# A graph-and-recurrence kernel: the graph step's orders changed, and x of the first five output pairs added on TensorE

## What was changed

In a graph step TensorE turns the run ends (`turn_ends`) ahead of the first group of `add_up`, and the expansion to edges (`expand`) comes ahead of the last group (ahead of the last two in `finale`). VectorE takes `weights` of the next unit ahead of `shrink_sum` and `grow_sum`; in `finale` `grow_sum` comes ahead of the last unit's messages, and a `fin_norm` ahead of the last `shrink_sum` and `grow_sum`. A factor of -2^-13 goes from an instruction of VectorE into the copy by ScalarE that follows. In the output stage, x of pairs 0 to 4 is put into the pair's PSUM bank by a matmul with the identity (`add_x`), three of them in `check` ahead of the agreement's matmul, two after the logits; ScalarE copies the sums of these five pairs out of PSUM, between its scalings. The first logits come after the agreement's matmul instead of ahead of it.

```diff
@@ -642,14 +642,14 @@
                 def fin_turned(j):
                     act.wait_ge(yT_psum, j + 2)
                     act.wait_ge(proj_psum, 2 * j + 2)
-                    act.activation(yT[:, :, :], yT_p, ACT.Copy).then_inc(yT_ready, 1)
+                    act.activation(yT[:, :, :], yT_p, ACT.Copy, scale=-2.0 ** -13).then_inc(yT_ready, 1)
 
                 def end_turned(j, slot):
 
                     act.wait_ge(yT_psum, j + 2)
                     act.sem_inc(waited, 1)
                     act.wait_ge(proj_psum, 2 * j)
-                    act.activation(yT_end[slot][:, :, :], yT_end_p, ACT.Copy).then_inc(yT_ready, 1)
+                    act.activation(yT_end[slot][:, :, :], yT_end_p, ACT.Copy, scale=-2.0 ** -13).then_inc(yT_ready, 1)
 
                 def fin_projected(j, half):
                     w = unit(act, 2, j, NW - 1)
@@ -837,16 +837,16 @@
 
                 def step(i, m, k):
                     turn_logits(i + 1, m + 1)
+                    turn_ends(i + 1, m + 1)
                     add_up(i, m, 0)
-                    turn_ends(i + 1, m + 1)
-                    add_up(i, m, 1)
                     tile_maxima(i + 1, m + 1)
+                    index(i + 3, m + 3, k, True)
                     if m > 0:
                         fin_turn(i - 1)
+                    add_up(i, m, 1)
                     add_up(i, m, 2)
-                    index(i + 3, m + 3, k, True)
+                    expand(i + 1, m + 1)
                     add_up(i, m, 3)
-                    expand(i + 1, m + 1)
                     if m > 0:
                         fin_project(i - 1, 0)
                     spread(i + 2, m + 2)
@@ -871,12 +871,12 @@
                 def finale(i, m, k):
                     u = i + 1
                     turn_logits(u, m + 1)
+                    turn_ends(u, m + 1)
                     add_up(i, m, 0)
-                    turn_ends(u, m + 1)
+                    tile_maxima(u, m + 1)
                     add_up(i, m, 1)
-                    tile_maxima(u, m + 1)
+                    expand(u, m + 1)
                     add_up(i, m, 2)
-                    expand(u, m + 1)
                     add_up(i, m, 3)
                     for g in range(GROUPS):
                         add_up(u, m + 1, g, True)
@@ -1092,7 +1092,7 @@
 
                 def fin_sum(j, slot):
 
-                    chain = stepper(fin_step, 13, j)
+                    chain = stepper(fin_step, 12, j)
                     total = done_acc[:, slot, :].rearrange("p (h r) -> p h r", h=HEADS)
                     xr = xf[:, slot, :].rearrange("p (h r) -> p h r", h=HEADS)
                     one = slice(slot, slot + 1)
@@ -1111,15 +1111,17 @@
 
                     chain(dve.tensor_copy(lnvar[:, one], var[:, one].bitcast(I32)))
                     chain(dve.tensor_scalar(rstd[:, one].bitcast(I32), lnvar[:, one], -0.5, 1597463007.0, ALU.mult, ALU.add))
-                    for c in (-3.0, -12.0, -768.0):
+                    for c in (-3.0, -12.0):
                         chain(dve.tensor_scalar(t2[:, one], rstd[:, one], rstd[:, one], var[:, one], ALU.mult, ALU.mult))
                         chain(dve.scalar_tensor_tensor(out=rstd[:, one], in0=t2[:, one], scalar=c, in1=rstd[:, one],
                                                        op0=ALU.add, op1=ALU.mult))
-                    dve.tensor_scalar(rstd[:, one], rstd[:, one], -2.0 ** -13, None, ALU.mult).then_inc(rstd_ready, 1)
+                    chain(dve.tensor_scalar(t2[:, one], rstd[:, one], rstd[:, one], var[:, one], ALU.mult, ALU.mult))
+                    dve.scalar_tensor_tensor(out=rstd[:, one], in0=t2[:, one], scalar=-768.0, in1=rstd[:, one],
+                                             op0=ALU.add, op1=ALU.mult).then_inc(rstd_ready, 1)
 
                 def fin_two(j):
 
-                    chain = stepper(fin_step, 26, 0, 13 * j)
+                    chain = stepper(fin_step, 24, 0, 12 * j)
                     total = done_acc[:, 0:2, :].rearrange("p b (h r) -> p b h r", h=HEADS)
                     xr = xf[:, 0:2, :].rearrange("p b (h r) -> p b h r", h=HEADS)
                     two = slice(0, 2)
@@ -1143,10 +1145,13 @@
                     for c in (-3.0, -12.0, -768.0):
                         chain(dve.tensor_tensor(t2[:, two], rstd[:, two], rstd[:, two], ALU.mult))
                         chain(dve.tensor_tensor(t2[:, two], t2[:, two], var[:, two], ALU.mult))
-                        chain(dve.scalar_tensor_tensor(out=rstd[:, two], in0=t2[:, two], scalar=c, in1=rstd[:, two],
-                                                       op0=ALU.add, op1=ALU.mult))
-                    dve.tensor_scalar(rstd[:, two], rstd[:, two], -2.0 ** -13, None, ALU.mult).then_inc(rstd_ready, 2)
-                    dve.sem_inc(fin_step, 26 - chain.count())
+                        root = dve.scalar_tensor_tensor(out=rstd[:, two], in0=t2[:, two], scalar=c, in1=rstd[:, two],
+                                                        op0=ALU.add, op1=ALU.mult)
+                        if c == -768.0:
+                            root.then_inc(rstd_ready, 2)
+                        else:
+                            chain(root)
+                    dve.sem_inc(fin_step, 24 - chain.count())
 
                 def fin_norm(j, slot):
                     dve.wait_ge(rstd_ready, j + 1)
@@ -1168,9 +1173,9 @@
                     index(i + 3, m + 3)
                     spread(i + 2, m + 2, k)
                     run_ends(i + 2, m + 2, k)
+                    weights(i + 1, m + 1)
                     shrink_sum(i, m, k)
                     grow_sum(i, m)
-                    weights(i + 1, m + 1)
                     if finish:
                         fin_sum(i, m % 2)
 
@@ -1188,14 +1193,14 @@
                     node_maxima(u, m + 1, k)
                     shrink_sum(i, m, k)
                     weights(u, m + 1)
+                    grow_sum(i, m)
                     messages(u, m + 1, 0)
-                    grow_sum(i, m)
                     messages(u, m + 1, 1)
                     messages(u, m + 1, 2)
                     fin_two(i - 1)
+                    fin_norm(i - 1, 1)
                     shrink_sum(u, m + 1, k)
                     grow_sum(u, m + 1)
-                    fin_norm(i - 1, 1)
                     fin_norm(i, 0)
                     fin_sum(u, 2)
                     fin_norm(u, 2)
@@ -1457,9 +1462,9 @@
             sums = sb4("sums", [128, 2, 7])
             total = sb4("total", [128, 2])
             (blin_in, out_step, factors_ready, logit_psum, mask_done, both_done, fw_scaled, bw_scaled,
-             pair_psum, x_done, stored, const_ready, twice_done, twice_again, logit_again) = map(sem4, (
+             pair_psum, x_done, sum_out, stored, const_ready, twice_done, twice_again, logit_again) = map(sem4, (
                  "blin_in", "out_step", "factors_ready", "logit_psum", "mask_done", "both_done", "fw_scaled",
-                 "bw_scaled", "pair_psum", "x_done", "stored", "const_ready", "twice_done", "twice_again",
+                 "bw_scaled", "pair_psum", "x_done", "sum_out", "stored", "const_ready", "twice_done", "twice_again",
                  "logit_again"))
             RC = 20
             EARLY = 3
@@ -1469,9 +1474,15 @@
             logit_p = [bank[i] for i in (4, 6, 7)]
             pair_p = [bank[(0, 1, 2, 3, 5, 4, 6, 7)[j % 8]] for j in range(len(pairs5))]
 
+
+            BY_ACT = 5
+
             def store(eng, j):
                 ws = pairs5[j]
-                eng.wait_ge(x_done, j + 1)
+                if j < BY_ACT:
+                    eng.wait_ge(sum_out, j + 1)
+                else:
+                    eng.wait_ge(x_done, j - BY_ACT + 1)
                 for lo, hi in PARTS:
                     eng.dma_start(out.rearrange("(w p) f -> p w f", p=WIN)[lo:hi, ws[0]:ws[-1] + 1, :],
                                   x1[lo:hi, ws[0]:ws[-1] + 1, :]).then_inc(stored, 16)
@@ -1633,23 +1644,37 @@
                                          wdiff[:, a, :], twice(a, KS * c0, KS * c1), start=(a == 0), stop=(a == 1))
                     last.then_inc(signal, 1)
 
+                def add_x(j):
+                    ws = pairs5[j]
+                    pe.matmul(pair_p[j][0:WIN, 0:256 * len(ws)], ident[0:WIN, 0:WIN],
+                              x1[:, ws[0]:ws[-1] + 1, :].rearrange("p w d -> p (w d)"), start=True, stop=False,
+                              skip_group_check=True)
+
                 def check(r, n):
                     if isinstance(r, int):
 
-                        pe.wait_ge(factors_ready, 2)
-                        pe.wait_ge(twice_done, 2)
-                        logits(0, logit_psum)
+                        pe.wait_ge(x_back, 32 * NW)
+                        for q in range(2):
+                            pe.wait_ge(act_done[q], 2 * (WARM + KS))
+                            pe.wait_ge(th_ready[q], 2 * (WARM + KS) - 1)
+                        pe.sem_inc(waited4, 1)
```

(26 more changed lines are left out.)

## What the kernel has to compute

```python
def gnn(x, edge_index, W, att_src, att_dst, bias):   # 4 heads of 64
    h = (x @ W).reshape(N, HEADS, HEAD_DIM)
    e = leaky_relu(a_src[src] + a_dst[dst], 0.2)     # a_* = einsum(h, att_*)
    e = exp(e - segment_max(e, dst)[dst])
    alpha = e / segment_sum(e, dst)[dst]
    return segment_sum(alpha[:, :, None] * h[src], dst).reshape(N, 256) + bias

def ffn(x, ...):
    lstm_out = lstm(x, W_ih, W_hh, b_ih, b_hh)
    g = argmax(lstm_out @ W_lin.T + b_lin, -1)[..., None]
    w = g * lstm_out
    inc = cumsum(w, axis=1)
    return 2.0 * lstm_out + (inc - w) * fw_att + (inc[:, -1:] - inc) * bw_att

x = x + gnn(layernorm(x), ...)
x = x + ffn(layernorm(x)[None], ...)[0]
```

## Where the time went without the edit

| | before |
|---|---|
| time, median of 3 runs | 922.84 us (922.14 to 924.13) |
| the profiled execution's own time | 920.79 us |
| its span | 919.0 us |
| PE busy | 738.9 us (80%) |
| DVE busy | 715.3 us (78%) |
| ACT busy | 534.7 us (58%) |
| POOL busy | 409.6 us (45%) |
| graph steps | about 80 to 607 us of the span |
| LSTM | about 638 to 873 us |
| output stage | about 873 to 919 us |

### One profiled run, no edit

One profiled execution on the slowest core, in us unless ns is written; L12 is line 12 of the kernel. 1 busy time (PEld: TensorE's weight loads), 2 busy tenths in 40 slices (PEclk: granted clock), 3 DMA queues, 4 the chain that ended last, 5 costly groups with the idle time before them and its releaser, 6 DMA issues. The chain is left out here.

```text
span 919.0 us, 31476 instructions
## 1 busy us (share of the span) xinstructions
PE 738.9 (80%) x10681; PEld 633.7 (69%) x10681; DVE 715.3 (78%) x2195; ACT 534.7 (58%) x1503; POOL 409.6 (45%) x448
## 2 busy tenths in 40 slices
PE   7852567788688887778888888877999999999987
PEld 4641455566566665556666666656999999999847
DVE  6756478878688888688788888874788888888868
ACT  3441145554444455455544455556788888888892
POOL 2047777777777777677677777501000000000000
PEclk9975789978788888787788888899999999999989
DMA  7885455555555555555555555411000000000004
GB/s 183 261 187 132 124 145 148 149 142 147 140 149 149 147 140 143 134 141 147 134 151 145 146 145 143 117 50 29 10 21 17 17 17 19 13 17 17 6 3 140
DMA packets 78765, 98.01 MB, mean 107 GB/s; under 512 B 23804, under 2 KB 65341, under 8 KB 78653
## 3 DMA queue, kind: packets, MB, share of 16 engines
q0 software_dynamic: 19968, 56.26, 23.7%
q1 hardware_dynamic: 56116, 38.22, 15.9%
q10 hardware_dynamic: 2570, 2.34, 0.9%
HBM read 79.27 MB, written 17.49 MB: 105 GB/s over the span
## 5 line engine op out<-in xcount | busy, mean ns | idle before, releaser
L543 POOL DMA_INDIRECT work<-node_table,src_p x416 | 400.4, 962 | 182.6 <-issue 128.8
L808 PE MATMUL bank<-work 128*128 128x260 f32 x832 | 259.7, 466 | 19.0 <-DVE work L1079 16.3
L1595 PE MATMUL bank<-h,w 128*128 128x62 f16 (+2 forms) x7168 | 225.5, 193 | 6.8 <-DVE h L1795 3.9
L1595 PEld LDWEIGHTS bank<-h,w 128*128 128x128 f16 x7168 | 221.9, 98 | 10.6 <-issue 8.4
L808 PEld LDWEIGHTS bank<-work 128*128 128x128 f32 x832 | 183.0, 232 | 61.6 <-DVE work L1079 26.1
L1579 POOL MEMSET arena<- 128x2 f32 x1 | 0.1, 102 | 243.3 <-DVE arena L1884 243.3
L640 ACT ACTIVATE work<-work,prob_a 128x65 f32<-128x65 f32 x416 | 102.5, 372 | 0.7 <-issue 0.7
L834 PE MATMUL bank<-yT,wihT 128*128 128x125 f32 x800 | 100.4, 279 | 1.5 <-ACT yT L652 0.9
L1079 DVE TENSOR_TENSOR work<-work,bank 128x1040 f32<-128x1040 f32 x78 | 97.8, 1254 | 1.4 <-ACT bank L631 1.4
L627 ACT ACTIVATE shrink<-dm 128x4 f32<-128x4 f32 x26 | 5.3, 205 | 157.5 <-DVE acc L1086 140.3
L771 PE MATMUL bank<-ident,slog 128*64 128x128 f32 x26 | 9.7, 374 | 106.5 <-DVE slog L1025 94.1
(11 more groups left out here) (247 smaller groups left out, 1098.7 us busy)
## 6 DMA issues: line engine op xcount, KB each, us to landing
work<-node_table,src_p POOLq DMA_INDIRECT x416
done_acc<-node_acc SPq DMA_DIRECT2D x27, 127.0 KB
acc<-node_acc SPq DMA_DIRECT2D x26, 130.0 KB
node_acc<-acc SPq DMA_DIRECT2D x26, 130.0 KB
xf<-in_x SPq DMA_DIRECT2D x27, 125.0 KB
x_new<-xf SPq DMA_DIRECT2D x27, 125.0 KB
node_acc<-arena SPq DMA_DIRECT2D x5, 568.8 KB
arena<-in_x SPq DMA_DIRECT2D x5, 560.0 KB
```

What stands on the lines that cost most here:

```text
L543: pool.indirect_dma_start(out=gath[t][:, i, :], out_offset=None, in_=table, in_offset=bass.IndirectOffsetOnAxis(src_p[t][:, i:i + 1], 0)). ...
L808: last = pe.matmul(agg_p, onehot[:, i, :], gath[m % 3][:, i, 0:MSG], start=(i == 0), stop=(i == TILES - 1))
L1595: last = pe.matmul(dest[:, s - slots[0], ca:cb], w16[:, wpart, kk, 128 * m:128 * m + 128], h16[q][:, part, kk, ca:cb], start=False, stop=f ...
```

## Expected

GpSimd's gathers, 20.0 us a graph step, were taken to bound the loop, and TensorE to become the output stage's limit. 922.8 - 2.5 (graph) - 2.8 (output) = 917.5 us, between 913.5 and 920.8.

## Measured

The kernel now needs 0.78% less time.

| | before | after |
|---|---|---|
| time, median | 923.23 us (922.14 to 924.13, 4 runs) | 915.11 us (912.87 to 917.15, 4 runs) |
| ratio | | 0.9922, 95% interval 0.9897 to 0.9948 |
| the profiled execution's own time, span | 920.79 us, 919.0 us | 917.15 us, 915.2 us |
| PE, DVE, ACT, POOL busy | 738.9, 715.3, 534.7, 409.6 us | 732.1, 707.7, 532.7, 407.9 us |

8.1 us less. The two profiled executions differ by only 3.6 us: that of before was faster than its timed runs, that of after the slowest of its own.

The account below looks back on a forecast made before the run.

Parts of the forecast that it names:

- 2.5 us from the graph stage: Graph steps and finale: new order, shorter lag at the last unit and the finale's loss together give -2.5 us.
- 2.8 us from the output stage: Output stage: earlier branch and five adds shed by VectorE, 5.4 us, of which 2.8 us are counted.
- the gathers pace the loop: Graph step: GpSimd's 16 gathers of 0.95 us with 0.30 us between, 20.0 us, bound what a shorter step can give.
- The forecast had estimated 2 us: Last unit of the graph stage: landing of the last gather's data after its issue, estimated at 2 us.
- The first step that failed in the graph stage: Graph step: most of VectorE's 2.11 us idle goes, weights start earlier; VectorE drops to about 19 us, then waits for gathers.
- The second step that failed in the graph stage: End of the graph loop: only VectorE's lag at the last unit, 3 us, reaches the end.
- the finale gives some back: Finale: two add_up groups of about 2 us follow the expansion; messages waiting for ScalarE's onehot parts come some 1.5 us later.
- 1 us returned: Finale: the earlier norm and sum return about 1 us.
- The step that failed in the output stage: Output stage: TensorE gets two more x matmuls, 0.88 us each, and becomes the limit; of 5.4 us, 2.8 us count.
- The branch came sooner as forecast: Output stage: agreement's matmul leaves the queue behind logits of 3.67 us; branch and masks come about 2.5 us sooner.
- The five adds were shed: Output stage: VectorE sheds five adds of 0.59 us, 2.9 us.
- TensorE would become the limit: Output stage: TensorE, nearly as late as VectorE, gets two x matmuls of 0.88 us after the logits and becomes the limit.

## Review

### Why the total was right and three of its steps were not

The prediction was 917.5 us, 2.5 us from the graph stage and 2.8 us from the output stage. Measured were 915.11 us against 923.23 us, 8.1 us less. The total lay in its range, but the first of the two terms was too small and the second too large; that these errors in part cancel is luck.

**The main cause of the outcome is the graph stage.** With the graph stage changed alone the kernel took 914.57 us against 922.26 us (ratio 0.9915, 0.9889 to 0.9942); with the output stage changed alone 921.10 us (0.9990, 0.9971 to 1.0010). VectorE no longer waits 47.8 us over the loop for the turned run ends, so it comes sooner to its copy of the next unit's source indices, and GpSimd finds them ready. With the graph stage changed alone the 416 gathers follow each other without a hold and end at 580.75 us instead of 589.54 us. All eight traces agree: in the four with the whole new order of the graph stage GpSimd's idle times between gathers come to 0 to 2.1 us beyond the usual 0.30 us, in the four with the old order or with one move put back to 6.2 to 11.2 us. TensorE's granted clock is not the cause: over the loop it was 0.84 before, 0.85 in the whole change and 0.86 with the turn of the run ends put back, which had no gain.

**That the gathers pace the loop: as a floor right, as VectorE's wait only at first.** The forecast was 16 gathers of 1.25 us a step as the floor. With the graph stage changed alone they took 523.7 us from first to last, 1.26 us each, no idle time between two over 0.3 us. VectorE waited for their data in the first steps, up to 221.25 us; from the loop's next turn on it copied a unit's logits 2.4 to 8.6 us behind the issue of the unit's last gather and never waited for one. The Trainium skill, "Perfetto Trace Analysis", section "DMA Instruction — SWDGE (GPSIMD)", says that the profiler's end of such a DMA is the last descriptor written and not the data moved. The trace agrees: the last gather of one unit ended at 218.79 us, and VectorE stood waiting for its data until 221.25 us, 2.46 us later. The forecast had estimated 2 us.

**The first step that failed in the graph stage: that VectorE's step falls from 20.5 to about 19 us and the rest becomes waiting for gathers.** From the copy of one unit's logits to that of the next (units 1 to 24) it took 20.7 us on average before, 20.4 us in the whole change and 20.2 us with the graph stage changed alone. The wait for the run ends went to zero, but one for the expansion came in its place (17.4 us over the loop in the whole change, 28.9 us with the graph stage alone): TensorE now waits for the next edges' load (22.4 and 20.9 us) ahead of two groups of sums that the expansion stands behind.

**The second step that failed in the graph stage: that only VectorE's lag at the last unit, 3 us, reaches the end.** It took the time of the last gather as fixed. The lag did not shrink: from the end of that gather's issue to the copy of its logits it was 4.9 us before and 5.6 us with the graph stage changed alone. What moved was the gather itself, 8.8 us sooner. Before, GpSimd had been held by VectorE: seven idle times of 0.37 to 2.67 us, 6.2 us in all beyond the usual 0.30 us, each of which ended a fixed time (0.87 to 0.88 us or 3.68 us) behind VectorE's copy of the source indices. A row that showed part of it was in the trace of before (3.9 us of waits for the indices, the longest 2.7 us), and the forecast did not use it. The floor had been seen, but not that the kernel stood 9.4 us above it (533.1 us from first to last against 523.7 us). Some 3 us of these are shorter issues (400.4 against 397.2 us busy). They do not go with the gain: with the turn of the run ends put back, and no gain, the issues took 397.3 us; what shortened them is open.

**That the finale gives some back: right.** From the copy of the last logits to the finale's held messages it takes 11.2 us before and 13.0 us with the graph stage changed alone, 1.7 us more, and up to the LSTM's start 0.8 us more (43.6 and 44.3 us); forecast were 1.5 us, with 1 us returned. In the other three traces with this order it is 0.0 to 0.4 us more up to the LSTM's first tanh.

**The step that failed in the output stage: that 2.8 of 5.4 us remain.** The branch came sooner as forecast: from the last tanh to VectorE's first instruction behind it 10.9 us became 8.2 us (2.5 us were forecast, 2.7 us measured). The five adds were shed. Yet the stage took 42.4 us, as before (42.3). That TensorE would become the limit was said; its size was not. Its first logits behind the branch started 12.6 us after the last tanh before and 11.3 us in the whole change, so about half of the 2.7 us reached it; what holds it there is not shown. From these logits on it works 21.4 us without a gap, the two late matmuls with x (1.7 us) among them, and VectorE waits 4.45 us for it, more than the 2.9 us of the shed adds. The logits ahead of the branch did not set this: they start 1.3 us later after the last tanh (4.2 us against 2.9 us), since they now wait behind the agreement, and their 12 passes took 6.92 us at a mean granted clock of 0.76. But with the output stage changed alone the 12 passes took 5.28 us at 1.00, TensorE then stood idle 2.01 us, and the stage was no shorter (42.6 us). That TensorE's queue is the limit was shown by taking work from it: without the two late matmuls the stage fell to 41.2 us, without any matmul with x to 41.3 us, though VectorE had two or all five adds back. So the agreement ahead of the logits is worth about 1 us (the stage without any of the change took 42.3 and 43.0 us in two traces), and the two late matmuls with x cost about that.

**Whether a single move carries the graph gain: no.** With only the turn of the run ends put back the kernel took 923.65 us against 922.26 us of before (1.0014, 0.9990 to 1.0039). With only the turn of the next indices put back it took 928.29 us (1.0059, 1.0036 to 1.0082): VectorE copies these indices itself and then waited 39.5 us for them, and GpSimd was held again, 11.0 us in all beyond the usual 0.30 us; 3.1 us more lie behind the last logits, for a reason that is not shown. That second outcome had not been expected: the forecast put this move at nothing, the early turn had then looked like a cost, because TensorE waits there for the load, and it turned out to be a condition of the gain. What the earlier expansion, the earlier weights, the finale's order and the removed factor are worth by themselves was not tried.

### What to carry to other kernels

When a queue of transfers sets a floor, compare it with the queue's own span from first to last issue before pricing a change: idle time inside the queue, and what ended it, is what a faster consumer can give back, beside its lag at the end. Moves in an in-order schedule are worth something together: an instruction moved ahead makes the next producer's place matter, so try them one at a time only to learn, not to judge. Work moved off a busy engine is worth nothing if the engine that takes it has no gap on the path.

### What was not expected of the hardware

At the loop's turn, six steps apart, VectorE of the kernel before stands idle 3.79 us (until 245.96 us) and 3.62 us (until 372.13 us) ahead of its first copy, for a reason that the profile names only as issue. That makes steps of 24.0 and 24.2 us among those of 20 to 21 us, and GpSimd's longest hold (2.67 us, until 383.94 us) ends 12 us behind the second of the two turns seen so. In the three other kernels without the gain (the output stage changed alone, the turn of the run ends put back, that of the indices put back) a hold of 1.8 to 4.3 us ends about 12 us behind each of the two turns. With the graph stage changed alone the idle time is still 3.25 to 3.28 us, but the gathers run on through it. The Trainium skill, "Runtime: NRT & Kernel Launch", section "Instruction fetch mechanics", says that a taken branch to a place outside the fetched pages stalls for a fetch; the idle times fit that, but no run here tells a fetch from another cause.

TensorE's clock fell in the short gap ahead of the agreement. The six passes of `add_x` ran at a granted clock of 1.00; TensorE then stood idle 1.89 us, and the logits behind it ran at 0.52 for 3.5 us. Busy time in three stretches of the whole change (us, then busy us and instructions of PE, PEld, DVE, ACT and POOL, then granted clock, DMA share and GB/s):

```profile
867.80:870.60 2.80, 2.80 (x6) 1.01 (x6) 2.14 (x8) 1.89 (x3) 0.00 (x0) 1.00 0.00 0
872.50:876.00 3.50, 3.50 (x6) 1.60 (x7) 0.29 (x2) 3.50 (x4) 0.00 (x0) 0.52 0.02 5
876.10:885.00 8.90, 8.79 (x23) 3.88 (x22) 7.10 (x21) 8.90 (x13) 0.10 (x1) 1.00 0.02 6
```

0.52 is about 1.2 GHz, 1.00 is 2.4 GHz. A pass over 500 columns took 0.84 us in the second stretch and 0.42 us in the third.
